# A convolution pass that makes five of every 32 gathered columns on the chip instead of four

## The chip, the cores and the metric

One core of one Trainium2 chip runs the whole program as a single launch. The metric is device time in microseconds, a median over several runs. All arithmetic of the model runs on the chip; the host only lays out the inputs.

## The reference

Four graph layers are applied in turn to 6250 nodes of 64 features and 200,000 edges sorted by destination. Each layer normalizes its input, computes a message per edge and sums the messages at the destination. The first layer is a hyperbolic convolution of three rounds, and it is the one that changes here:

```python
for i in range(3):
    ...
    ht = logmap0(h, c)
    msgs = edge_weight[:, None] * ht[edge_col]      # gather a row of 64 per edge
    agg = jax.ops.segment_sum(msgs, edge_row, num_segments=6250)
    ...
x = x + h
x = x + attention(layernorm(x)); x = x + mlp(layernorm(x)); x = x + attention(layernorm(x))
```

## The kernel before

Nodes lie in 49 tiles of 128 (T is 49). Edges are placed in order of their destination tile and cut into columns of 128 edges, one edge a partition. Two columns are a group of 256 edges, 16 groups are a block (BODY), and 49 blocks (NCH) hold all edges. A group on the border of two destination tiles is worked on once for each, so a pass has 832 items in 52 iterations of 16 (ITER), on 784 groups.

A convolution pass ("gcn", three of the six passes) needs, for each edge, the row of its source node. The rows lie in `table` in device memory. GpSimd gathers them by an indirect DMA of one column each, `area<-table,idx` (L561), into `G`, a ring of four blocks. SyncE waits for each group's landing, counts it in `rows_here` (L510), and loads the next indices (L501).

Of the 32 columns of a block the last four (ON_CHIP) are not gathered but made on the chip from the table, which is kept in SBUF as three bf16 parts (`table_parts`):

- VectorE puts the four columns' source indices into `chosen` (`choose`, L895).
- TensorE spreads them over all partitions (`spread`, L1856), and ScalarE subtracts each partition's own row number, which gives `code`, 128 x 512 in bf16 (`code_made`, L1671).
- For each of the 49 table tiles VectorE compares `code` with the tile's number (`tile_hots`, L904), a one-hot tile of 512 columns. The tiles go through a ring of SLOTS = 8 in the buffers that the profile calls OHT and V.
- TensorE multiplies each of the four one-hot blocks with the table tile's three parts, 192 columns (`rows_from_table`, L1868), summing over the 49 tiles in PSUM.
- VectorE adds the three parts and writes the rows into `G` (`take_rows`, L913), and signals `taken`.

The items themselves: VectorE makes two one-hot matrices weighted with the edge weights (`weighted_one_hot`, L874), TensorE multiplies them with the two columns of `G` (`sums`, L1846, four instructions), and VectorE adds the result to the sums of the destination tile (`add_up`, L974), one item later.

The order on each engine is the order in which the code is written; there is no scheduler. An iteration is 16 steps u. In step u VectorE does the one-hot tiles of the step (four: TILES_A_STEP), the weighted one-hots of item u, in steps 10 and 13 `choose` for the next block and `take_rows`, and then `add_up` of item u - 1. TensorE does the tile matmuls of the step, in step 13 the spread for the next block, and then the sums of item u. So tiles are made in steps 0 to 12, 49 being 12 x 4 + 1. `need_rows` lets VectorE wait for `rows_here` in one step of four. At the start of an iteration VectorE loads the iteration's schedule into registers (L420). In the first pass it also unpacks five blocks ahead what the later passes read (`unpack`), in the second it unpacks for the attention pass (`unpack_a`), both between two iterations; the third pass has neither. The last three iterations have no on-chip columns.

Waits that tie the loops together: a gather of block i waits until item (i - 1) x 16 + q is summed (`used`), and `take_rows` waits until all 49 tiles are multiplied (`tile_used`).

## Time and profile before

| | us |
|---|---|
| median of 3 runs | 13984.06 (13979.69 to 13986.72) |
| profiled execution | 13995.75 |
| its span | 13993.9 |

| engine | busy us | share of the span | instructions |
|---|---|---|---|
| TensorE matmuls (PE) | 9676.7 | 69% | 80168 |
| TensorE weight loads (PEld) | 9203.2 | 66% | 80169 |
| VectorE (DVE) | 9559.1 | 68% | 37878 |
| ScalarE (ACT) | 4250.1 | 30% | 12450 |
| GpSimd (POOL) | 10047.5 | 72% | 10294 |

The span is that of the program on the engines; the profiled execution's own time is 1.9 us more. The shares are averages over stages with different limits: sorting of the edges up to about 2320 us, the three convolution passes up to about 7750 us, then attention, MLP and attention. In the rows, L numbers are lines of the kernel; "idle before" is time an engine stood ahead of an instruction, and the name behind the arrow is what ended it; PEclk is the granted clock of TensorE, 1.00 for 2.4 GHz and 0.50 for 1.2 GHz.

### The profile page before, as it was taken

How to read it: one execution, taken by the hardware profiler on the slowest of the kernel's cores; microseconds unless marked ns; L12 is line 12 of the kernel's file. 1: busy time of each engine (PE TensorE's matmuls, PEld its weight loads, DVE VectorE, ACT ScalarE, POOL GpSimd, SP SyncE). 2: the span in 40 equal slices, each digit the busy share in tenths (PEclk: the TensorE clock that was granted, in tenths of full speed). 3: DMA queues.
4: the chain of work that ended last, by engine and by line, in shares of the span. 5: the costliest groups of instructions: out<-in, count | busy, mean ns of one | idle time of the engine just before them, and what ended most of it. 6: DMA issues, size and time to landing. Idle time of an engine off the chain costs nothing.

```text
span 13993.9 us, 350673 instructions
## 1 busy us (share of the span) xinstructions
PE 9676.7 (69%) x80168; PEld 9203.2 (66%) x80169; DVE 9559.1 (68%) x37878; ACT 4250.1 (30%) x12450; POOL 10047.5 (72%) x10294
## 2 busy tenths in 40 slices
PE   0000003777757777678887699999677777899999
PEld 0000002777757777677777699999566665899999
DVE  7881003777767888777766566666888888666666
ACT  1000000000000000000000466666577775566665
POOL 3777775777767777677777577777477776777776
PEclk9995556888868888788888555555788887555555
DMA  0110112333312222111111111111111111111111
GB/s 24 26 26 24 26 26 43 47 46 46 47 37 42 42 42 43 34 30 26 26 26 27 26 27 27 27 27 27 22 30 30 30 30 26 30 27 27 26 27 26
DMA packets 973490, 436.40 MB, mean 31 GB/s; under 512 B 731615, under 2 KB 819807, under 8 KB 972418
## 3 DMA queue, kind: packets, MB, share of 16 engines
q0 software_dynamic: 329280, 316.62, 12.4%
q10 hardware_dynamic: 520512, 70.69, 3.0%
q1 hardware_dynamic: 123522, 47.30, 1.4%
q14 instruction: 133, 1.09, 0.0%
q8 instruction: 43, 0.70, 0.0%
HBM read 382.81 MB, written 44.50 MB: 31 GB/s over the span
## 4 chain that ended last, share of the span: by engine, by line
PE 41%; POOL 22%; issue 15%; DVE 9%; DVEq 5%; ACT 5%; DMA 2%; ACTq 1%; POOLq 0%; SPq 0%
PE bank L1868 13%; POOL area L561 12%; POOL packed L539 10%; PE bank L1944 8%; PE bank L1936 7%; PE bank L1846 5%; PE bank L1927 4%; DVEq L420 3%; DMA area<-table,idx 2%; PE bank L1918 2%; PE bank L2029 1%; ACT OHT L1624 1%; ACT ZR L1615 1%; DVE area L608 1%; ACT ZR L1618 1%
## 5 line engine op out<-in xcount | busy, mean ns | idle before, releaser
L561 POOL DMA_INDIRECT area<-table,idx x8722 | 8513.1, 976 | 3195.0 <-issue 2405.5
L1868 PE MATMUL bank<-area,OHT 128*128 128x192 bf16 x14700 | 1961.2, 260 | 801.7 <-DVE OHT L904 801.7
L539 POOL DMA_INDIRECT packed<-area,slab_pos x1568 | 1534.2, 978 | 683.2 <-issue 495.4
L1671 ACT ACTIVATE OHB<-bank,const 128x512 bf16<-128x512 f32 x150 | 103.1, 687 | 6156.7 <-PE bank L1856 4919.2
L1868 PEld LDWEIGHTS bank<-area,OHT 128*128 128x128 bf16 x14700 | 1414.6, 111 | 836.5 <-DVE OHT L904 811.4
L1846 PE MATMUL bank<-area,OH 128*128 x9984 | 1620.5, 292 | 430.8 <-DVE ACC L974 350.2
L1868 PE MATMUL bank<-area,V 128*128 128x192 bf16 x14112 | 1878.2, 259 | 0.0
L874 DVE TENSOR_SCALAR OH<-const,DL,W 128x128 f32<-128x128 f32 x4992 | 1568.7, 363 | 314.7 <-SPq L510 239.6
L1846 PEld LDWEIGHTS bank<-area,OH 128*128 128x128 f32 x9984 | 1458.7, 212 | 492.0 <-issue 476.3
L1944 PE MATMUL bank<-ZR,OH 128*128 128x65 f32 x7040 | 1691.0, 419 | 64.0 <-DVE ZR L1180 63.3
L1944 PEld LDWEIGHTS bank<-ZR,OH 128*128 128x128 f32 x7040 | 1604.7, 333 | 93.1 <-issue 68.7
L1936 PEld LDWEIGHTS bank<-pair,OHT 128*128 128x128 f32 x7040 | 1606.4, 333 | 0.0
L1936 PE MATMUL bank<-pair,OHT 128*128 128x2 f32 x7040 | 1497.7, 335 | 0.0
L904 DVE TENSOR_SCALAR OHT<-OHB 128x512 bf16<-128x512 bf16 x3675 | 1124.4, 306 | 393.8 <-issue 381.0
L1868 PEld LDWEIGHTS bank<-area,V 128*128 128x128 bf16 x14112 | 1321.7, 104 | 15.2
L1579 ACT ACTIVATE V<-OHB,EL 128x128 f32<-128x128 bf16 x3520 | 1123.8, 390 | 119.4 <-DVE OHB L1127 60.0
L904 DVE TENSOR_SCALAR V<-OHB 128x512 bf16<-128x512 bf16 x3528 | 1068.0, 303 | 0.0
L1856 PE MATMUL bank<-const,chosen 128*128 128x128 f32 x1200 | 170.7, 286 | 1280.7 <-DVE chosen L624 1280.7
L1856 PEld LDWEIGHTS bank<-const,chosen 128*128 128x128 f32 x1200 | 149.7, 195 | 1281.3 <-DVE chosen L624 1281.3
L1587 ACT ACTIVATE OHT<-bank,const 128x512 f32<-128x512 f32 x880 | 605.3, 688 | 1199.9 <-PE bank L1918 1199.9
L974 DVE TENSOR_TENSOR ACC<-ACC,bank 128x64 f32 x2496 | 549.4, 220 | 570.6 <-PE bank L1846 507.8
L1927 PE MATMUL bank<-const,V 128*128 128x128 f32 x3520 | 931.1, 417 | 1.7 <-ACT V L1579 0.9
(318 smaller groups left out, 16064.5 us busy)
## 6 DMA issues: line engine op xcount, KB each, us to landing
area<-table,idx POOLq DMA_INDIRECT x8722, 2.4
area<-packed ACTq DMA_DIRECT2D x440, 64.0 KB
area<-packed ACTq DMA_DIRECT2D x832, 32.0 KB
area<-in_payload SPq DMA_DIRECT2D x98, 256.0 KB
packed<-area,slab_pos POOLq DMA_INDIRECT x1568
SRC<-area ACTq DMA_DIRECT2D x800, 1.0 KB
table<-area SPq DMA_DIRECT2D x6, 1690.0 KB, 5.4
idx<-SRC SPq DMA_DIRECT2D x588, 8.0 KB
```

What stands on the lines that cost most here:

```text
L539: pool.indirect_dma_start(out=packed_rows, out_offset=bass.IndirectOffsetOnAxis(ap=slab_pos[:, h, c:c + 1], axis=0), in_=slab[:, h, c, :], ...
L561: pool.indirect_dma_start(out=(GA if kind == ATT else G)[:, slot * 2 * BODY + 2 * q + c, :], out_offset=None, in_=table, in_offset=bass.In ...
L874: o = v.tensor_scalar(OH[:, q, c, :], iota, DL[:, at], W[:, at], ALU.is_equal, ALU.mult)
L904: v.tensor_scalar(tile_hot(tile), code, float(tile), None, ALU.is_equal).then_inc(tile_ready, 1)
L974: v.tensor_tensor(acc, acc, ps_a[r % 2][:, 0:D], ALU.add).then_inc(acc_done, 1)
L1579: o = a.activation(V_A[:, r % 2, c, :], OHB_A[:, q, c, :], ACT.Identity, scale=-BIG, bias=EL[:, r, c:c + 1])
L1587: a.activation(OHT_A[:, r % 2, :, :], ps_m[r % 2][:, :].rearrange("p (s c) -> p s c", s=CA), ACT.Identity, scale=-1.0, bias=ones[:, 0:1]). ...
L1846: o = pe.matmul(ps_a[r % 2][:, 0:w], OH[:, q, c, :], parts[c], start=c == 0, stop=c == 1)
L1868: o = pe.matmul(ps_rows[c // 2][:, c % 2 * 3 * D:(c % 2 + 1) * 3 * D], tile_hot(tile)[:, c * P:(c + 1) * P], table_parts[:, tile, :, :].re ...
L1927: o = pe.transpose(ps_x[r % 2][:, c * P:(c + 1) * P], V_A[:, r % 2, c, :], ident)
L1936: o = pe.matmul(ps_e[r % 2][:, 2 * c:2 * c + 2], OHT_A[:, r % 2, c, :], pair[:, r, :], start=True, stop=True)
L1944: o = pe.matmul(ps_a[r % 2][:, 0:ROW], OH_A[:, q, c, :], ZR_A[:, r % 2, c, :], start=c == 0, stop=c == CA - 1)
```

## The change

Five columns of a block are made on the chip instead of four. The fifth is the second column of group 13, whose first column is still gathered. So GpSimd issues 27 gathers a block instead of 28. A one-hot tile has 640 columns, the ring has six of them instead of eight, and a step takes five tiles (TILES_C) instead of four, so tiles are made in steps 0 to 9. Each tile is five matmuls, the fifth column's rows go to a third PSUM bank, and `take_rows` has a third reduction, of half the size, and moves from step 13 to step 11. ScalarE makes `code` by two instructions. `need_rows` waits in the steps 1, 5, 9 and 13 instead of 2, 6, 10 and 14, and SyncE counts group 13 after the on-chip rows are taken.

```diff
-ON_CHIP = 4
+ON_CHIP = 5
-SLOTS = 8
+SLOTS = 6
+TILES_C = 5
...
-        ps_code = bank[4]
+        ps_code = [bank[4][:, c * P:(c + 1) * P] for c in range(4)] + [bank[1][:, 0:P]]
...
+        def row_place(c):
+
+            return (2, 0) if c == 0 else ((c - 1) // 2, (c - 1) % 2 * 3 * D)
...
-            if u % 4 == 2 or (u == 0 and isinstance(i, int)):
-                eng.wait_ge(rows_here, (quad[(u + 2) // 4 if u else 0] & 1023) + (ROWS_BEFORE[n] + 1))
+            if u % 4 == 1 or (u == 0 and isinstance(i, int)):
+                eng.wait_ge(rows_here, (quad[(u + 3) // 4] & 1023) + (ROWS_BEFORE[n] + 1))
...
+                            if PLAN[n][0] == GCN and q == end - 1 and h == 1:
+                                sp.wait_ge(gathered[LANDS[n]][q], i * 16 + (landed(n) // 2 + 16))
+                                continue
...
+                    if PLAN[n][0] == GCN:
+                        sp.wait_ge(taken[2], i + (n * NCH + 1))
+                        sp.sem_inc(rows_here, 1)
...
-                            for c in range(2):
+                            for c in range(1 if kind == GCN and q == fetched(n) - 1 else 2):
...
-                    for tile in range(u * TILES_A_STEP, min((u + 1) * TILES_A_STEP, T)):
+                    for tile in range(u * TILES_C, min((u + 1) * TILES_C, T)):
                         need(v, tile_used, j + max(tile - SLOTS + 1, 0))
                         v.tensor_scalar(tile_hot(tile), code, float(tile), None, ALU.is_equal).then_inc(tile_ready, 1)
...
-                    for k in range(ON_CHIP // 2):
-                        q = BODY - ON_CHIP // 2 + k
+                    for k in range(2):
                         got = ps_rows[k][:, 0:6 * D].rearrange("p (s k c) -> p s c k", s=2, k=3)
-                        v.tensor_reduce(G[:, on_chip_col(i, q), 0:D], got, AX.X, ALU.add).then_inc(taken[k], 1)
+                        v.tensor_reduce(G[:, on_chip_col(i, BODY - 2 + k), 0:D], got, AX.X, ALU.add).then_inc(taken[k], 1)
+                    got = ps_rows[2][:, 0:3 * D].rearrange("p (s k c) -> p s c k", s=1, k=3)
+                    at = ds((i & (RING - 1)) * (2 * BODY) + (2 * BODY - ON_CHIP), 1)
+                    v.tensor_reduce(G[:, at, 0:D], got, AX.X, ALU.add).then_inc(taken[2], 1)
...
-                    if on_chip and u == 13:
+                    if on_chip and u == 11:
                         take_rows(i)
...
-                a.activation(code, ps_code[:, 0:ON_CHIP * P], ACT.Identity, bias=own_row).then_inc(code_ready, 1)
+                a.activation(code[:, 0:4 * P], bank[4][:, :], ACT.Identity, bias=own_row)
+                a.activation(code[:, 4 * P:5 * P], ps_code[4], ACT.Identity, bias=own_row).then_inc(code_ready, 1)
...
-                    for tile in range(u * TILES_A_STEP, min((u + 1) * TILES_A_STEP, T)):
+                    for tile in range(u * TILES_C, min((u + 1) * TILES_C, T)):
                         pe.wait_ge(tile_ready, i * T + (n * NCH * T + tile + 1))
                         for c in range(ON_CHIP):
-                            o = pe.matmul(ps_rows[c // 2][:, c % 2 * 3 * D:(c % 2 + 1) * 3 * D],
+                            k, at = row_place(c)
+                            o = pe.matmul(ps_rows[k][:, at:at + 3 * D],
                                           tile_hot(tile)[:, c * P:(c + 1) * P],
                                           table_parts[:, tile, :, :].rearrange("p k c -> p (k c)"),
```

On TensorE, before, the last tile of an iteration (step 12) is followed by the sums of item 12 (L1846) and the spread of four columns (L1856); REGISTER_ALU and ISA rows are waits, registers and settings:

```order
L1866 REGISTER_ALU
L1868 MATMUL bank<-area,OHT 128x192 x4
L1885 REGISTER_ALU
L1846 REGISTER_ALU
L1846 ISA
L1846 MATMUL bank<-area,OH 128x64
L1846 ISA
L1846 MATMUL bank<-area,OH 128x64
L1853 REGISTER_ALU
L102 REGISTER_ALU
L1856 MATMUL bank<-const,chosen 128x128 x4
```

On TensorE of the change, the last tile (step 9, L1883) is followed by the sums of item 9 and then of item 10 (L1860), with no tile between them:

```order
L1883 MATMUL bank<-area,OHT 128x192 x5
L1900 REGISTER_ALU
L1860 REGISTER_ALU
L1860 ISA
L1860 MATMUL bank<-area,OH 128x64
L1860 ISA
L1860 MATMUL bank<-area,OH 128x64
L1900 REGISTER_ALU
L1860 REGISTER_ALU
L1860 ISA
L1860 MATMUL bank<-area,OH 128x64
```

The sums of items 10 to 12 have moved behind the last tile; the spread, now of five columns, still comes after item 12.

On VectorE, before, the reductions of the on-chip rows (L913) stand in step 13, behind that step's weighted one-hots (L874) and the add-up (L974) of item 11:

```order
L974 TENSOR_TENSOR ACC<-ACC,bank 128x64
L874 ISA
L874 TENSOR_SCALAR OH<-const,DL,W 128x128
L874 ISA
L874 TENSOR_SCALAR OH<-const,DL,W 128x128
L908 REGISTER_ALU
L913 REGISTER_ALU
L913 ISA
L913 TENSOR_REDUCE area<-bank 128x2x64
L913 ISA
L913 TENSOR_REDUCE area<-bank 128x2x64
```

On VectorE of the change, they (L923, L926) stand in step 11, behind the weighted one-hots (L885) of item 11 and ahead of the add-up (L987) of item 10:

```order
L885 TENSOR_SCALAR OH<-const,DL,W 128x128
L919 REGISTER_ALU
L923 REGISTER_ALU
L923 ISA
L923 TENSOR_REDUCE area<-bank 128x2x64
L923 ISA
L923 TENSOR_REDUCE area<-bank 128x2x64
L926 ISA
L926 TENSOR_REDUCE area<-bank 128x64
L987 ISA
L987 TENSOR_TENSOR ACC<-ACC,bank 128x64
```

A third reduction is added and the group has moved two items ahead, with four items' one-hots and add-ups behind it instead of two.

## Rows read from the trace of the kernel before

**Rows 1.** Group of gathers in the second pass: instructions, busy us and mean ns, idle before

```profile
L561 POOL DMA_INDIRECT area<-table,idx x1363 | 1320.0, 968 | 415.5 <-issue 378.3 <-PE bank L1846 36.3 <-DMA idx<-SRC 0.9
```

**Rows 2.** Page, part 5, the costliest groups: all gathers, and the making of column codes

```profile
L561 POOL DMA_INDIRECT area<-table,idx x8722 | 8513.1, 976 | 3195.0 <-issue 2405.5
L1671 ACT ACTIVATE OHB<-bank,const 128x512 bf16<-128x512 f32 x150 | 103.1, 687 | 6156.7 <-PE bank L1856 4919.2
```

**Rows 3.** Chain of waits, one iteration of the second pass: start us, us, what

```profile
4980.07 2.74 PE bank L1868 x16
4982.81 0.70 PE bank L1846 x4
4983.52 1.32 PE bank L1868 x16
4984.84 0.42 PE bank L1846 x4
5014.21 2.74 PE bank L1868 x16
```

**Rows 4.** Chain of waits of the whole program: first tile matmuls of three iterations

```profile
2325.46 2.74 PE bank L1868 x16
4192.09 2.74 PE bank L1868 x16
6052.70 2.74 PE bank L1868 x16
```

**Rows 5.** Timeline of TensorE, the last sums of the three passes: start us, us, what

```profile
4072.11 1.96 PE L1846 MATMUL bank<-area,OH 128*128 x8 [0.54 <-DVE ACC L974]
5907.58 1.96 PE L1846 MATMUL bank<-area,OH 128*128 x8 [0.54 <-DVE ACC L974]
7738.53 1.97 PE L1846 MATMUL bank<-area,OH 128*128 x8 [0.54 <-DVE ACC L974]
```

**Rows 6.** Waits of TensorE in the second pass: us in total, times, longest us

```profile
PE bank L1868 <- DVE OHT L904: 347.1, 47, 7.6
```

**Rows 7.** Waits of VectorE in the third pass, 44 iterations

```profile
DVE OH L874 <- SPq L510: 136.2, 58, 4.9
```

**Rows 8.** Timeline of TensorE, end of a run in the second pass, and sums without tiles

```profile
5002.07 0.58 PE L1846 MATMUL bank<-area,OH 128*128 x4
5003.24 1.11 PE L1856 MATMUL bank<-const,chosen 128*128 128x128 f32 x8
...
5865.67 1.96 PE L1846 MATMUL bank<-area,OH 128*128 x8 [0.82 <-DVE ACC L974]
```

**Rows 9.** Windows (PE, PEld, DVE, ACT, POOL busy; PEclk): run of tiles; iterations without

```profile
4983.30:5007.20 23.90, 22.75 (x250) 22.35 (x249) 21.00 (x88) 0.69 (x1) 18.42 (x19) 1.00 0.15 27
5834.00:5909.50 75.50, 47.99 (x192) 43.05 (x192) 43.95 (x173) 0.00 (x0) 34.24 (x37) 0.50 0.12 25
```

**Rows 10.** Timeline of VectorE, tail and boundary of that iteration, [idle before <-releaser]

```profile
5002.85 0.22 DVE L974 TENSOR_TENSOR ACC<-ACC,bank 128x64 f32 x1 [0.80 <-PE bank L1846]
5003.03 0.62 DVE L874 TENSOR_SCALAR OH<-const,DL,W 128x128 f32<-128x128 f32 x2
5003.58 1.02 DVE L913 TENSOR_REDUCE area<-bank 128x384 f32 x2
...
5006.34 0.22 DVE L974 TENSOR_TENSOR ACC<-ACC,bank 128x64 f32 x1 [0.45 <-PE bank L1846]
...
5013.86 0.29 DVE L904 TENSOR_SCALAR OHT<-OHB 128x512 bf16<-128x512 bf16 x1 [2.49 <-issue]
```

**Rows 11.** Timeline of VectorE, a boundary of the first and of the third pass

```profile
3197.15 0.22 DVE L974 TENSOR_TENSOR ACC<-ACC,bank 128x64 f32 x1 [0.45 <-PE bank L1846]
...
3202.92 0.29 DVE L904 TENSOR_SCALAR OHT<-OHB 128x512 bf16<-128x512 bf16 x1 [2.40 <-issue]
...
6996.42 0.22 DVE L974 TENSOR_TENSOR ACC<-ACC,bank 128x64 f32 x1 [0.89 <-PE bank L1846]
6999.53 0.29 DVE L904 TENSOR_SCALAR OHT<-OHB 128x512 bf16<-128x512 bf16 x1 [2.88 <-issue]
```

More of the change, by code:

```diff
@@ L346, in build @@
         tile_ready, tile_used = sem("tile_ready"), sem("tile_used")
-        taken = [sem(f"taken{k}") for k in range(ON_CHIP // 2)]
+        taken = [sem(f"taken{k}") for k in range(3)]
         GCN, ATT, MLP = "gcn", "att", "mlp"
@@ L1249, in _ @@
             words_of = sched[0:1, WORD_OF, LAG:LAG + P * SCHED].rearrange("a (n f) -> a n f", f=4)
-            v.tensor_scalar(quads[0:1, :], words_of[:, :, 1], 1023, None, ALU.bitwise_and).then_inc(quads_made, 1)
+            v.tensor_scalar(quads[0:1, :], words_of[:, :, 0], 1023, None, ALU.bitwise_and).then_inc(quads_made, 1)
             v.wait_ge(quads_made, 1)
@@ L1855, in spread @@
                     for c in range(ON_CHIP):
-                        o = pe.matmul(ps_code[:, c * P:(c + 1) * P], chosen[:, c:c + 1].to_broadcast([P, P]), ident,
+                        o = pe.matmul(ps_code[c], chosen[:, c:c + 1].to_broadcast([P, P]), ident,
                                       start=True, stop=True)
@@ L1862, in rows_from_table @@
                     if u == 0:
-                        for k in range(ON_CHIP // 2):
+                        for k in range(3):
                             need(pe, taken[k], i + n * NCH)
-                    for tile in range(u * TILES_A_STEP, min((u + 1) * TILES_A_STEP, T)):
+                    for tile in range(u * TILES_C, min((u + 1) * TILES_C, T)):
                         pe.wait_ge(tile_ready, i * T + (n * NCH * T + tile + 1))
                         for c in range(ON_CHIP):
-                            o = pe.matmul(ps_rows[c // 2][:, c % 2 * 3 * D:(c % 2 + 1) * 3 * D],
+                            k, at = row_place(c)
+                            o = pe.matmul(ps_rows[k][:, at:at + 3 * D],
                                           tile_hot(tile)[:, c * P:(c + 1) * P],
                                           table_parts[:, tile, :, :].rearrange("p k c -> p (k c)"),
-                                          start=tile == 0 and c % 2 == 0, stop=tile == T - 1 and c % 2 == 1)
+                                          start=tile == 0 and at == 0, stop=tile == T - 1 and (k == 2 or at > 0))
                         o.then_inc(tile_used, 1)
```

## The prediction

> **What bounds the kernel now.** I read the page for the shares, the windows of the three convolution passes, the group of gathers, the chain of the whole program for the starts of the passes, and then one iteration of the second pass row by row. Only the three convolution passes change. Each has 52 iterations of 16 items; the on-chip rows belong to the first 49.
>
> Two loops run side by side in a pass, and the reader is to see both. GpSimd issues 28 gathers for each of the 49 blocks of groups, and in the second pass it never waits: 1363 gathers take 968 ns each, with 415.5 us of idle before them that is 0.30 us of issue each [rows 1]. So a gather costs 1.27 us (the whole kernel's mean is 976 ns [rows 2], so I use 1.28), and a pass is 28 x 49 x 1.28 = 1756 us of gathers. The other loop is that of TensorE and VectorE. In the second pass its iteration starts at 4980.07 and again at 5014.21, which is 34.14 us [rows 3]; from 4192.09 to the end of the last sums at 5909.54 (5907.58 + 1.96) the pass takes 1717.45 us [rows 4, 5], and 48 x 34.14 = 1638.7 leaves 78.7 us for the three iterations without on-chip rows. TensorE waits for VectorE's tiles there 47 times, once an iteration and for 7 us, so at the start of one and nowhere else in its run of tiles [rows 6]. In the third pass VectorE waits 136.2 us in 44 iterations for rows that SyncE reports late [rows 7]: there the gathers set the pace. So in the second pass the two loops are about even, and in the first and third the compute loop has some us an iteration in hand.
>
> What an iteration consists of: 12 steps of 16 tile matmuls and 4 sum matmuls (1.32 + 0.42 us, [rows 3]), the first at low clock (2.74 + 0.70), then a 49th tile and item 12. At 5003.24 this run ends and the column codes are spread [rows 8]. The run is at a granted clock of 1.00, the 2.4 GHz level, from 4983.3 to 5007.2 [rows 9]. Then comes a tail in which items 13, 14 and 15 and the reductions of the on-chip rows go back and forth between VectorE and TensorE, up to the add-up at 5006.34, and then a boundary up to the next first tile at 5013.86: 7.52 us, of unpacking and register loads [rows 10]. The boundary is 3.11 us in the third pass (6996.42 to 6999.53) and 5.77 us in the first (3197.15 to 3202.92) [rows 11]. So without waits for rows an iteration of the third pass takes 34.14 - 7.52 + 3.11 = 29.7 us, and one of the first 34.14 - 7.52 + 5.77 = 32.4 us.
>
> **The change part by part.** *Gathers.* One of 28 goes: 49 x 1.28 = 63 us less of GpSimd in a pass, and its DMA with it. A block of gathers then takes 34.6 us; as 52 iterations eat 49 blocks, gathers alone would allow 34.6 x 49 / 52 = 32.6 us an iteration, where 28 allow 33.8.
>
> *TensorE's run.* 49 more tile matmuls an iteration at 1.32 / 16 = 0.0825 us: +4.04 us. The run has ten steps (nine of 25 matmuls, one of 20) instead of 12 and a bit, so the sums of items 10, 11 and 12 (3 x 0.42 = 1.26 us) leave it: +2.78 us net. The stretch at low clock at its start I leave as it is.
>
> *VectorE inside the run.* A step on TensorE is now 25 x 0.0825 + 0.42 = 2.48 us. A tile of 640 columns instead of 512 costs VectorE between nothing and a quarter more than the 0.29 us of [rows 10]; five at 0.36 us, two one-hots (0.55) and an add-up (0.18) are at most 2.5 us, and less since neighbours overlap. With six slots the fifth tile of a step may be written only when TensorE has used the fourth of the step before; it is not needed until 1.6 us into the next step. So I take nothing here. Without that cover it is a rival below.
>
> *The tail, which is what is late next.* It now has six items, 10 to 15, instead of three, and three reductions instead of two. They are not behind tile matmuls any more. Durations: an add-up 0.18 (5002.85 to 5003.03), two weighted one-hots 0.55 (to 5003.58), a reduction 1.02 / 2 = 0.51; the third has half the elements, somewhere between 0 and 0.51, I take 0.3 [rows 10]. A set of sums takes 0.58 us and reaches VectorE 0.20 us after (5002.07 + 0.58 to 5002.85) [rows 8, 10]. From the end of the run, at zero: VectorE adds up item 9 (0.2 to 0.38), makes the one-hots of 11 (to 0.93), reduces (1.32, to 2.25), adds up 10 (2.43), one-hots of 12 (2.98), adds up 11 (3.16). TensorE gets item 12 at 3.2 and then, ahead of item 13, the spread of five columns: 8 instructions take 1.11 now [rows 8], 10 take 1.4, so to 5.0; item 13 is done at 5.5. VectorE adds it up from 5.7 to 5.9, makes the one-hots of 15 (6.4) and starts the add-up of 14, after which the boundary begins. The same point is 2.94 us behind the run now: a set of sums is done 0.16 us after the next may start (0.58 against 0.42), so from 5003.40 to 5006.34. So the tail grows by 3.5 us, the iteration by 2.8 + 3.5 = **6.3 us**, if TensorE stays at the high clock.
>
> It may not: where only sums run, without tiles, the clock is 0.50, the 1.2 GHz level, over 75 us [rows 9], and two sets of sums take 1.96 us there instead of about 1 [rows 8]. At that level item 12, the spread and item 13 of the chain above take 0.4 + 1.2 + 0.5 us more: +**8.4 us**. In the tail of now the high clock lasts to its end; the longer tail begins right behind the run in the same way and empties later. I take 7.0, a third of the way.
>
> *What is beside the path.* Choosing five columns stays at item 10. The reductions move from item 13 to 11. The wait for rows moves by one item at the same spacing. SyncE gets one more wait and the same count of signals; a row of block i is asked for an iteration after its reductions, except in the first three or so iterations of a pass, where it is asked for two items later. ScalarE makes the code in two instructions instead of one (0 to 0.69 us more by the first one's length, [rows 2]); it is done about 1.5 us behind the spread, 7 us into a tail that with the shortest boundary lasts 9.5, so the register loads hide it; without them it would cost up to 0.7 us.
>
> *Gather speed.* In the second pass, where 49 tiles an iteration are made on VectorE beside them, a gather takes 968 ns; the mean of all 8722, more than half of which belong to the other passes, is 976 [rows 1, 2]. The tiles have not slowed them. The Trainium skill (SBUF — State Buffer, "Who interferes with whom") says that a VectorE instruction in its two-port modes locks GpSimd out of a shared port for its whole length, which speaks against 25% longer tiles. By that rule each of the 49 tiles of an iteration would add its 0.3 us to the gathers, 15 us an iteration; the trace does not agree.
>
> **The sum**, against the profiled execution of 13995.75 us (11.7 above the median). First pass: from 2325.46 to 4074.07 it takes 1748.6 us [rows 4, 5]. After: 49 x (32.4 + 7.0) and for the three last iterations 78.7 less three unpackings (3 x 4.41, the difference of the boundaries), 65.5: 1996, **+247**. Second: 48 x 7.0 = **+336**; its first iteration waits for the first gathers either way. Third, from its third iteration at 6052.70 to 7740.50: 1687.8 [rows 4, 5]; after 47 x 36.7 + 65.5 = 1790, **+103**. Together +686: 14682, and 11.7 less for a median is **14670 us**. In the first and third pass part of the loss is paid by the slack that gathers leave now, which the numbers from start to end contain.
>
> With 6.3 the sum is 213 + 302 + 70 = +585 (14569), with 8.4 it is 316 + 403 + 168 = +887 (14871). Where hand-overs overlap better than my chain has them by 0.5 us, 70 us less: 14500. Range 14500 to 14890.
>
> **The rivals.**
> - *The gathers stay the bound* (faster). Then three passes lose 63 us each: 13984 - 189 = 13795. For it: GpSimd never waits now [rows 1]. Against: it needs an iteration under 32.6 us in all three passes, so growth of at most 0.2 us in the first, and the second, at 34.14 already, would have to shrink; without the second it is 13858. Chance 0.07; it ends on the fast side only if growth is below about 1 us.
> - *Only TensorE's extra work counts* and the three items stay hidden: +2.8 us. First pass 49 x 35.2 + 65.5 (+42), second +134, third at the gathers' 32.6 (-60): about 14100. For it: items 13 to 15 cost only 1 us each now. Against: nothing stands in front of items 10 to 12 to hide them. Chance 0.07.
> - *The ring of six starves TensorE.* If each step waits for the last tile (0.2 of signal and 0.29 of tile), ten steps cost 5 us more in 146 iterations: +730, about 15400. Against: TensorE has no such wait with eight slots and shorter steps [rows 6], and six still hold one step and a tile. Chance 0.05.
> - *Gathers stand still while a tile is made*, by 0.3 us for each of 49 tiles: 34.6 + 14.7 = 49.3 us a block, 49.3 x 147 = 7250 us for the three passes instead of 5270, about 15960. Against: gathers beside tiles are no longer than the others [rows 1, 2]. Chance 0.01. This is the rule of the Trainium skill that is named above.
>
> **Chances.** The forecast, slower inside the range, 0.8; the others as above. A change under 0.2% (28 us, about what a measurement of this kernel can tell) needs the growth to fall between the first two rivals: 0.02, taken from the second. So faster 0.07, same 0.02, slower 0.91.
>
> **What would show it.** Right: iterations of about 41, 39 and 37 us in the second, first and third pass; GpSimd waiting for TensorE's sums in all three; no wait of VectorE for rows in the third; a run of ten steps of 2.48 us and a tail of 6.4 to 8.5 us. Wrong: TensorE waiting for tiles inside the run (the ring), gathers with no wait and iterations under 34 us (the first rival), or a step of the run that isn't 2.48 us.

## The result and the profile after

| | kernel before | changed kernel |
| --- | --- | --- |
| median time | 13983.46 us (13975.23 to 13986.72, 8 runs) | 14667.39 us (14664.31 to 14675.28, 8 runs) |
| span of the profiled execution | 13993.9 us | 14662.7 us |
| mean granted clock of TensorE | 0.716 | 0.732 |

The changed kernel is **slower by 4.9%**: ratio 1.0491, 95% interval 1.0479 to 1.0502. 14670 us were forecast.

First, where the time went by stage. These are TensorE's last sums of the three convolution passes in the changed kernel (start us, us, what), the answer to [rows 5]:

```profile
4298.91 1.11 PE L1860 MATMUL bank<-area,OH 128*128 x4 [0.24 <-DVE OH L885]
...
6463.71 1.11 PE L1860 MATMUL bank<-area,OH 128*128 x4 [0.37 <-DVE OH L885]
...
8399.48 1.11 PE L1860 MATMUL bank<-area,OH 128*128 x4 [0.23 <-DVE OH L885]
```

The ends are 4300.02, 6464.82 and 8400.59. From end to end the passes are longer than in [rows 5] by 226 us (the first), 2164.8 - 1835.5 = 329 us (the second) and 1935.8 - 1831.0 = 105 us (the third): 660 of the 669 us between the two spans. The remaining 9 us lie in the passes that the change doesn't touch.

Who waits for whom has turned round. GpSimd's waits for sums, first in the kernel before (4200 to 5700 us), then in a window of each pass of the changed kernel (2700 to 4200, 4450 to 6340, 6700 to 8290 us; us in total, times, longest us):

```profile
POOL area L561 <- PE bank L1846: 31.1, 102, 0.3
...
POOL area L572 <- PE bank L1860: 232.1, 127, 6.7
...
POOL area L572 <- PE bank L1860: 372.9, 143, 7.6
...
POOL area L572 <- PE bank L1860: 143.0, 135, 3.7
```

The gathers themselves, in the second of these windows (busy us, mean ns, idle before), next to [rows 1]:

```profile
L572 POOL DMA_INDIRECT area<-table,idx x1247 | 1180.9, 947 | 709.5 <-PE bank L1860 372.9 <-issue 336.6
```

The 36.3 us of [rows 1] that are put down to sums are gaps of at most 0.3 us each, as long as the others between two gathers. Now the gaps are up to 7.6 us long, together 8.1 us an iteration in the second pass (372.9 in 46). VectorE's waits in the third pass say the same from the other side:

```profile
DVE ACC L987 <- PE bank L1860: 146.2, 193, 1.7
DVE OHT L915 <- issue: 123.0, 43, 2.9
DVE V L915 <- PE bank L1883: 17.3, 45, 0.5
DVE OHT L915 <- PE bank L1883: 9.8, 39, 0.4
```

The wait for rows (SPq) of [rows 7], 136.2 us, is gone. The two last rows are the ring of six: VectorE waits for a free slot, 27 us in 43 iterations. TensorE pays nothing for it. Its waits in the second pass (us in total, times, longest us), next to [rows 6]:

```profile
PE bank L1883 <- DVE OHT L915: 316.6, 46, 7.1
PE bank L1860 <- DVE ACC L987: 88.3, 93, 1.3
PE bank L1860 <- DVE OH L885: 43.4, 47, 1.0
```

It waits for a tile once an iteration, at the start, as before. The two rows of sums (L1860) that wait for VectorE's add-ups and one-hots are the longer tail: in the kernel before TensorE waits 35.6 us for add-ups in its second pass (4192 to 5799 us), and not for one-hots.

One iteration of the second pass on the chain of waits (start us, us, what), which answers to [rows 3]:

```profile
4997.79 4.18 PE bank L1883 x25
5001.97 0.72 PE bank L1860 x4
5002.69 2.06 PE bank L1883 x25
5005.18 2.06 PE bank L1883 x25
...
5038.86 4.18 PE bank L1883 x25
```

5038.86 - 4997.79 = 41.07 us instead of 34.14. A step of the run is 2.49 us (5002.69 to 5005.18). The median distance between first tiles is 39.2, 41.0 and 36.8 us in the three passes.

The tail, on TensorE (start us, us, what), answering to [rows 8]:

```profile
5146.93 1.03 PE L1860 MATMUL bank<-area,OH 128*128 x8
5148.90 0.65 PE L1860 MATMUL bank<-area,OH 128*128 x4 [0.94 <-DVE OH L885]
5150.66 0.65 PE L1860 MATMUL bank<-area,OH 128*128 x4 [1.11 <-DVE ACC L987]
5151.15 1.33 PE L1870 MATMUL bank<-const,chosen 128*128 128x128 f32 x10
5152.32 1.06 PE L1860 MATMUL bank<-area,OH 128*128 x8
```

and the same on VectorE, answering to [rows 10]:

```profile
5147.70 0.22 DVE L987 TENSOR_TENSOR ACC<-ACC,bank 128x64 f32 x1 [1.21 <-PE bank L1860]
5147.89 0.76 DVE L885 TENSOR_SCALAR OH<-const,DL,W 128x128 f32<-128x128 f32 x2
5148.44 1.02 DVE L923 TENSOR_REDUCE area<-bank 128x384 f32 x2
...
5149.37 0.35 DVE L926 TENSOR_REDUCE area<-bank 128x192 f32 x1
5149.64 0.21 DVE L987 TENSOR_TENSOR ACC<-ACC,bank 128x64 f32 x1
...
5153.77 0.21 DVE L987 TENSOR_TENSOR ACC<-ACC,bank 128x64 f32 x1
...
5161.09 0.33 DVE L915 TENSOR_SCALAR OHT<-OHB 128x640 bf16<-128x640 bf16 x1 [2.49 <-issue]
```

The first row of TensorE holds the sums of items 9 and 10. Item 9's are done at about 5147.51 (5146.93 + 0.58), the add-up of item 14 starts at 5153.77: the tail is 6.3 us, where it was 2.94. The third reduction takes 0.27 us (5149.37 to 5149.64).

Last, the clock. Windows of the changed kernel (start and end us, length; PE, PEld, DVE, ACT, POOL busy us; PEclk, DMA share, GB/s): the first step of a run, and the rest of the iteration up to the tail's end, next to [rows 9]:

```profile
5121.40:5125.40 4.00, 4.00 (x26) 3.84 (x25) 2.78 (x11) 0.00 (x0) 0.00 (x0) 0.50 0.03 5
5125.50:5154.00 28.50, 25.84 (x287) 25.43 (x285) 23.95 (x86) 0.94 (x2) 20.90 (x23) 1.00 0.14 25
```

In this iteration the tail is at 1.00 (2.4 GHz) to its end. The first step of a run, behind 7 us in which TensorE did nothing, is at 0.50 (1.2 GHz), and it is a longer step now: 25 matmuls in 4.18 us against 16 in 2.74.

One iteration does not stand for all three passes. Here are the spreads of two neighbouring iterations of the third pass, on TensorE:

```profile
7007.57 1.33 PE L1870 MATMUL bank<-const,chosen 128*128 128x128 f32 x10
...
7043.10 1.94 PE L1870 MATMUL bank<-const,chosen 128*128 128x128 f32 x10
```

The second spread takes 1.94 us, as the clock falls to 0.50 within it. By the trace's clock records the tail falls to the low level in 23 of the first 48 iterations of the first pass and in 24 of the third's, and in the second pass in the first iteration alone. A tail that falls is 0.8 us (first pass) to 1.0 us (third) longer. The run ahead of it is 0.8 us shorter, with 1.6 us less at the low level at its start, so that the iteration as a whole differs by only 0.2 us.

### The profile page after: what moved, and what is told of

Read it like the earlier page. It is cut to its first block, busy times and chain, and to the rows that moved or that the text cites. A ratio compares the mean times of both kernels' runs of the same rounds, so it can differ in the third digit from the quotient of the medians.

```text
span 14662.7 us, 366455 instructions
## 1 busy us (share of the span) xinstructions
PE 10401.1 (71%) x87671; PEld 9897.8 (68%) x87672; DVE 10105.0 (69%) x38025; ACT 4286.4 (29%) x12600; POOL 9839.1 (67%) x10147
## 4 chain that ended last, share of the span: by engine, by line
PE 50%; POOL 16%; issue 12%; DVE 10%; DVEq 6%; ACT 4%; ACTq 1%; DMA 1%; POOLq 0%; SPq 0%
PE bank L1883 22%; POOL packed L550 10%; PE bank L1959 7%; PE bank L1860 6%; PE bank L1951 6%; POOL area L572 6%; PE bank L1942 3%; DVEq L425 3%; PE bank L1933 2%; PE bank L1870 1%; PE bank L2044 1%; ACT OHT L1637 1%; ACT ZR L1628 1%; DVE OH L885 1%; DVE ACC L987 1%
## 5 line engine op out<-in xcount | busy, mean ns | idle before, releaser
L572 POOL DMA_INDIRECT area<-table,idx x8575 | 8306.3, 969 | 4084.3 <-issue 2332.5
L1883 PE MATMUL bank<-area,OHT 128*128 128x192 bf16 x18375 | 2289.9, 259 | 707.1 <-DVE OHT L915 707.1
L1883 PEld LDWEIGHTS bank<-area,OHT 128*128 128x128 bf16 x18375 | 1700.8, 105 | 747.5 <-DVE OHT L915 717.8
L1883 PE MATMUL bank<-area,V 128*128 128x192 bf16 x17640 | 2166.5, 257 | 0.0
L1860 PE MATMUL bank<-area,OH 128*128 x9984 | 1607.4, 294 | 465.3 <-DVE ACC L987 300.3
L1860 PEld LDWEIGHTS bank<-area,OH 128*128 128x128 f32 x9984 | 1445.1, 212 | 547.1 <-issue 544.1
L1883 PEld LDWEIGHTS bank<-area,V 128*128 128x128 bf16 x17640 | 1639.5, 105 | 15.0
L885 DVE TENSOR_SCALAR OH<-const,DL,W 128x128 f32<-128x128 f32 x4992 | 1556.5, 358 | 73.7 <-issue 33.4
L915 DVE TENSOR_SCALAR OHT<-OHB 128x640 bf16<-128x640 bf16 x3675 | 1235.3, 336 | 523.7 <-issue 381.2
L915 DVE TENSOR_SCALAR V<-OHB 128x640 bf16<-128x640 bf16 x3528 | 1202.6, 341 | 139.2 <-PE bank L1883 68.7
L1870 PE MATMUL bank<-const,chosen 128*128 128x128 f32 x1500 | 224.3, 302 | 1278.3 <-DVE chosen L635 1278.3
L1870 PEld LDWEIGHTS bank<-const,chosen 128*128 128x128 f32 x1500 | 198.4, 207 | 1278.9 <-DVE chosen L635 1278.9
L987 DVE TENSOR_TENSOR ACC<-ACC,bank 128x64 f32 x2496 | 547.7, 219 | 653.1 <-PE bank L1860 551.6
```

What stands on the lines that cost most here:

```text
L572: pool.indirect_dma_start(out=(GA if kind == ATT else G)[:, slot * 2 * BODY + 2 * q + c, :], out_offset=None, in_=table, in_offset=bass.In ...
L885: o = v.tensor_scalar(OH[:, q, c, :], iota, DL[:, at], W[:, at], ALU.is_equal, ALU.mult)
L915: v.tensor_scalar(tile_hot(tile), code, float(tile), None, ALU.is_equal).then_inc(tile_ready, 1)
L987: v.tensor_tensor(acc, acc, ps_a[r % 2][:, 0:D], ALU.add).then_inc(acc_done, 1)
L1860: o = pe.matmul(ps_a[r % 2][:, 0:w], OH[:, q, c, :], parts[c], start=c == 0, stop=c == 1)
L1883: o = pe.matmul(ps_rows[k][:, at:at + 3 * D], tile_hot(tile)[:, c * P:(c + 1) * P], table_parts[:, tile, :, :].rearrange("p k c -> p (k c) ...
```

## The experiments

The theory: the fifth column lengthens TensorE's run, the items 10 to 12 lose the tile matmuls that stood beside them, the compute loop becomes the bound in all three passes, and the gather that is saved is worth nothing. The rivals put the loss on the ring of six, on VectorE's longer tiles, or on the gathers.

**The ring alone.** In the kernel before:

```
-SLOTS = 8
+SLOTS = 6
```

> The kernel before with a ring of six one-hot tiles instead of eight, nothing else. Theory (the loss is TensorE's fifth column plus items 10 to 12 that lose their cover): no change, 13984 us within 0.2%, since TensorE waits for a tile only once an iteration, at its start. Rival (the smaller ring starves TensorE or holds VectorE up): slower, by at least 1 us an iteration of the second pass, +50 us, up to +240 us if every one of 12 steps waits 0.4 us.

14012.78 us, ratio 1.0020 (1.0011 to 1.0029). 29 us more, but not in the passes that use the ring: their last sums end at 7738.87 us against 7740.50 [rows 5]. The time lies behind them, in code that the edit leaves alone: from there to the end of the span it is 6281 us instead of 6253. The 1568 gathers of the last attention pass, in this kernel (busy us, mean ns, idle before):

```profile
L561 POOL DMA_INDIRECT area<-table,idx x1568 | 1552.6, 990 | 563.5 <-issue 469.6 <-DMA idx<-SRC 86.0 <-DVE ZR L1180 7.9
```

are busy for 1529.0 us at 975 ns in the kernel before. The ring of six costs the convolutions nothing at four tiles a step; why those gathers take 990 ns stays open.

**Eight slots in the changed kernel**, two more tiles of 640 columns in free room of the one-hot buffer:

```
-SLOTS = 6
+SLOTS = 8
```

> The changed kernel with eight slots again (two more tiles of 640 columns in free room of the one-hot buffer). Theory: no change, 14667 us within 0.3%. Rival (six slots hold TensorE up at five tiles a step): faster, by 0.5 us or more an iteration, below 14600 us.

14679.27 us, ratio 1.0497 (1.0482 to 1.0511); the iteration of the second pass keeps its 41.0 us. With five tiles a step too the ring is no part of the loss.

**Four tiles a step in the changed kernel:**

```
-TILES_C = 5
+TILES_C = 4
...
+                    if on_chip and u == 13:
+                        take_rows(i)
                     if live(0):
                         weighted_one_hot(g, u, i, u % 8, quad)
...
-                    if on_chip and u == 11:
-                        take_rows(i)
```

> The changed kernel with four tiles a step instead of five, and the reductions in item 13 again, ahead of its one-hots. Theory: the tail has three items again, so an iteration keeps only the fifth column (+4.0), the third reduction (+0.3) and a longer stretch at low clock (+0.4): about 37, 39 and 34.4 us in the three passes, 2.1 us less than the changed kernel in some 144 iterations, 14365 us. Rival (the step is without effect, the fifth column alone made it slow): 14667 us as the changed kernel. Rival (the step of five is what costs, the column is hidden): below 14050 us.

14388.4 us, ratio 1.0289 (1.0274 to 1.0305): 279 of the 302 us expected. The medians are 37.5, 39.7 and 34.2 us (in the second pass 38.6 and 39.9 alternate). TensorE's starts of two neighbouring runs there:

```profile
5044.11 0.98 PE L1883 MATMUL bank<-area,OHT 128*128 128x192 bf16 x5 [6.93 <-DVE OHT L915]
...
5083.99 0.98 PE L1883 MATMUL bank<-area,OHT 128*128 128x192 bf16 x5 [6.75 <-DVE OHT L915]
```

They are 39.88 us apart. So the loss has two parts. The column by itself costs 405 us, and five tiles a step cost 279 on top of it, by taking away the cover of items 10 to 12: from the last tile to the last add-up ahead of the boundary it is 3.9 us here, in the mean of the second pass, and 6.7 in the changed kernel. The edit also puts the reductions ahead of item 13's one-hots, where the kernel before has them behind, so the 405 hold that order too. In the last variant below, whose second pass has four columns and this order, that pass is 27 us longer than in the kernel before.

**Five tiles a step in the kernel before**, with four columns and eight slots:

```
+TILES_C = 5
...
-                    for tile in range(u * TILES_A_STEP, min((u + 1) * TILES_A_STEP, T)):
+                    for tile in range(u * TILES_C, min((u + 1) * TILES_C, T)):
...
-                    if on_chip and u == 13:
+                    if on_chip and u == 11:
                         take_rows(i)
```

> The kernel before (four columns, ring of eight) with five tiles a step and the reductions in item 11. Theory: the tail gains three items (+3.1 us), the run loses their sums (-1.3), the low-clock stretch has more tiles (+0.3): +2.1 us an iteration. In the second pass that is +100 us, in the first 34.5 us against a gather pace of 33.8, +8 to +30 us, in the third nothing as the gathers hide it: 14095 us. Rival (tiles a step cost nothing): 13984 us. Rival (only the step costs): about 14600 us.

14126.68 us, ratio 1.0102 (1.0087 to 1.0118). The loss is in the second pass, as expected, but it is larger: that pass is 159 us longer from last sums to last sums, while the first and third are 13 and 12 us shorter, which neither theory expects. They are shorter at their very end. From the last run of tiles to the last sums these two passes take 102.6 and 105.9 us instead of 130.7 and 131.3: VectorE waits for rows there 37 us in the kernel before, but 3.5 and 7.2 here, as the gathers are ahead of the slower loop. Up to that run the two passes are 15 and 13 us longer. A tail of the second pass on TensorE, and the run behind it:

```profile
4953.91 1.11 PE L1847 MATMUL bank<-area,OH 128*128 x4 [0.83 <-DVE ACC L975]
4954.81 2.02 PE L1857 MATMUL bank<-const,chosen 128*128 128x128 f32 x8
4956.63 1.81 PE L1847 MATMUL bank<-area,OH 128*128 x8
...
4966.49 0.82 PE L1869 MATMUL bank<-area,OHT 128*128 128x192 bf16 x4 [6.57 <-DVE OHT L905]
...
5004.51 0.82 PE L1869 MATMUL bank<-area,OHT 128*128 128x192 bf16 x4 [6.33 <-DVE OHT L905]
```

The spread of eight takes 2.02 us instead of the 1.11 of [rows 8], and sums 1.11 instead of 0.58: here the longer tail does end at 1.2 GHz. Iterations of 38.0 and 38.6 us alternate with some of 36.0, the 2 us that were expected; those of 36.0 are the ones whose tail keeps the high clock. This is the case that the prediction weighed for the changed kernel. There it occurs in the first and third pass, and not in the second.

**TensorE or VectorE in the run.** Two kernels, each with one engine's fifth column taken out. First, TensorE's matmuls of the fifth column:

```
-                        for c in range(ON_CHIP):
+                        for c in range(1, ON_CHIP):
                             k, at = row_place(c)
...
-                    got = ps_rows[2][:, 0:3 * D].rearrange("p (s k c) -> p s c k", s=1, k=3)
+                    got = ps_rows[1][:, 0:3 * D].rearrange("p (s k c) -> p s c k", s=1, k=3)
```

> The changed kernel in which TensorE leaves out the matmuls of the fifth column (its row is taken from another column's sums instead, so that one row of 32 is another one than asked for); tiles of 640 columns, five a step, ring and gathers stay. Theory (TensorE's 25 matmuls set a step of 2.48 us, VectorE is busy 16.48 of 18.90 us in the run and is next): steps fall to between 2.07 us (TensorE) and 2.16 us (VectorE), and the low-clock step gets 0.4 us shorter: 3 to 4 us less an iteration, 144 iterations, 14090 to 14240 us. Rival (VectorE's longer tiles or the ring set the step): 14667 us.

14128.77 us (14098.95 to 14165.39), ratio 1.0107 (1.0090 to 1.0123). Its steps on the chain of waits (start us, us, what):

```profile
5018.21 1.65 PE bank L1883 x20
5019.86 0.42 PE bank L1860 x4
5020.28 1.65 PE bank L1883 x20
```

are 2.07 us: TensorE's pace again, with VectorE's tiles of 640 columns below it. Second, VectorE's fifth column:

```
-                        v.tensor_scalar(tile_hot(tile), code, float(tile), None, ALU.is_equal).then_inc(tile_ready, 1)
+                        v.tensor_scalar(tile_hot(tile)[:, 0:4 * P], code[:, 0:4 * P], float(tile), None, ALU.is_equal).then_inc(tile_ready, 1)
...
-                                          tile_hot(tile)[:, c * P:(c + 1) * P],
+                                          tile_hot(tile)[:, c % 4 * P:(c % 4 + 1) * P],
```

> The changed kernel in which VectorE makes tiles of 512 columns and TensorE reads the first block of a tile twice, all 25 matmuls of a step as before (the fifth column's row becomes that of the first). Theory (TensorE sets the step): no change, 14667 us within 0.3%. Rival (VectorE's longer tiles set it): 49 tiles x 0.03 to 0.06 us, 1.5 to 3 us an iteration, 14240 to 14450 us.

14662.99 us, ratio 1.0481 (1.0464 to 1.0498): no change. VectorE's longer tiles cost nothing.

**28 gathers again:**

```
-                            for c in range(1 if kind == GCN and q == fetched(n) - 1 else 2):
+                            for c in range(2):
                                 j = 2 * q - BODY * h + c
+                                spare = kind == GCN and q == fetched(n) - 1 and c == 1
                                 pool.indirect_dma_start(
-                                    out=(GA if kind == ATT else G)[:, slot * 2 * BODY + 2 * q + c, :], out_offset=None, in_=table,
+                                    out=spare_row if spare else (GA if kind == ATT else G)[:, slot * 2 * BODY + 2 * q + c, :], out_offset=None, in_=table,
```

> The changed kernel that issues 28 gathers a block again: the 28th fetches its rows into a spare tile that nobody reads, the fifth column is still made on chip. GpSimd then needs 33.8 us an iteration instead of 32.6. Theory (the compute loop is the bound at 39.2, 41.0 and 36.8 us an iteration in all three passes, so the gather saved is worth nothing): no change, 14667 us within 0.3%, and GpSimd's waits for TensorE's sums get shorter by about 1.2 us an iteration. Rival (gathers, their DMA or SyncE's counting still set some of the time): slower, by up to 63 us a pass, 14730 to 14860 us.

14669.84 us, ratio 1.0491 (1.0477 to 1.0505). GpSimd's waits in the second pass, in the window in which the changed kernel has 372.9 us:

```profile
POOL area L574 <- PE bank L1862: 314.6, 145, 6.4
```

58 us less in 46 iterations, 1.27 us each: the additional gather eats exactly so much of the waiting, and nothing else moves.

**The clock at a run's start.** The changed kernel, with fillers in the time in which TensorE stands idle:

```
+                        if on_chip and u == BODY - 1:
+                            for _ in range({0: 44, 1: 60, 2: 20}[n]):
+                                pe.matmul(bank[0][:, 0:3 * D], ident_b[:, :], table_parts[:, 0, :, :].rearrange("p k c -> p (k c)"),
+                                          start=True, stop=True)
```

> The changed kernel with filler matmuls on TensorE after the sums of an iteration's last item (128x192 bf16 into an unused bank: 44, 60 and 20 of them in the three passes, 0.0825 us each at the high clock, about as long as TensorE idles there). They read and write nothing that the result uses. Theory (the run starts at the 1.2 GHz level for 4.7 us because TensorE stood idle before it, and that stretch costs 2.3 us): iterations of 37, 38.7 and 34.5 us, 2.3 us less in 144 iterations, about 14340 us. Rival (the level at the start of a run has another cause, or the longer tail alone is the loss): iterations as they are, 14667 us; if fillers run at the low level they end too late and it is slower, up to 15000 us.

14555.21 us, ratio 1.0410 (1.0394 to 1.0426): 112 us less than the changed kernel, a third of what was expected. TensorE in two iterations that follow each other (start us, us, what):

```profile
5148.30 1.76 PE L1870 MATMUL bank<-const,chosen 128*128 128x128 f32 x10
...
5152.11 1.11 PE L1860 MATMUL bank<-area,OH 128*128 x4 [0.45 <-DVE ACC L987]
5153.01 6.50 PE L1905 MATMUL bank<-area,ident_b 128*128 128x192 bf16 x60
5160.01 0.58 PE L1883 MATMUL bank<-area,OHT 128*128 128x192 bf16 x5 [0.50 <-DVE V L915]
...
5188.19 1.33 PE L1870 MATMUL bank<-const,chosen 128*128 128x128 f32 x10
...
5191.67 5.11 PE L1905 MATMUL bank<-area,ident_b 128*128 128x192 bf16 x60
5198.51 0.59 PE L1883 MATMUL bank<-area,OHT 128*128 128x192 bf16 x5 [1.72 <-DVE OHT L915]
```

The runs begin at the high clock (0.58 us for five matmuls instead of 0.98 to 1.01), so the idle time ahead of a run is what lowers it. But in 27 of 47 iterations of the second pass, as the first one here, the tail now falls to the low level (the spread 1.76, sums 1.11, the fillers themselves 6.50 instead of 5.11), and part of the gain goes back: 38.7 and 39.9 us alternate where it was 41.0. In the first and third pass the same happens: the time at the low level in a mean iteration's tail grows from 1.3 to 4.0 us and from 1.5 to 3.2.

The same fillers in the kernel before:

> The kernel before with the same filler matmuls. Theory (in the second pass compute, 34.1 us, stands just above the gathers' 33.8, in the other passes below them): the compute loop drops to about 32.5, the second pass stops at the gathers' pace, 0.3 us less in 48 iterations, the other two passes unchanged: 13968 us, 16 less, 0.1%. Rival (gathers do not bind at 33.8): the second pass gains 1.6 us an iteration, 13905 us. Rival (fillers come too late or hold something up): slower.

14007.0 us, ratio 1.0018 (1.0009 to 1.0027). The second pass keeps 34.1 us an iteration: the fillers end 2.4 us ahead of the run, and it starts at the low level all the same. The first and third pass are 4 and 12 us longer. Nothing is gained, and what the gathers' pace would have allowed was not reached.

**Five columns where gathers are the bound.** Four columns in the first two passes, five in the third, four tiles a step, fillers ahead of the runs of the second and third pass:

```
+COLS_OF = [4, 4, 5]
-TILES_C = 5
+TILES_C = 4
...
-                        for c in range(ON_CHIP):
+                        for c in range(COLS_OF[n]):
...
+                            for _ in range({0: 0, 1: 60, 2: 20}[n]):
```

> Five columns on chip in the third pass alone, four in the first two; four tiles a step in all three, reductions in item 13 ahead of its one-hots; filler matmuls ahead of an iteration in the second (60) and third (20) pass. Theory: with four tiles a step and five columns the third pass took 34.2 us an iteration; fillers take 2 us off, so it falls to the gathers' pace of 27 gathers, 32.6 us: 1.2 us less in 47 iterations, 56 us; the second pass gains the 16 us of the fillers: 13984 - 72 = 13910 us. Rival (a saved gather is worth nothing in any pass): about 13970 us. Rival (the fifth column costs more than the fillers give back): above 14000 us.

13954.27 us, ratio 0.9980 (0.9971 to 0.9989): 29 us less, which as a total says little, as the ring alone moved it by as much in code that it doesn't touch. The third pass, from end to end, takes 1770.7 us instead of 1831.0:

```profile
5907.77 1.11 PE L1866 MATMUL bank<-area,OH 128*128 x4 [0.37 <-DVE OH L886]
...
7678.42 1.11 PE L1866 MATMUL bank<-area,OH 128*128 x4 [0.37 <-DVE OH L886]
```

That is the 60 us of a pass that runs 27 gathers a block instead of 28, the only place where the saved gather was worth that much. The gathers set the pace here: GpSimd's longest wait for sums in that pass is 0.3 us. The fillers alone do not give the gain, as with 28 gathers and the same fillers the third pass was 12 us longer; without fillers, in the kernel with five columns and four tiles a step, it was 11 us shorter. Part of the 60 is lost behind the convolution passes, where this kernel takes 18 us more, with the gathers of the last attention pass at 990 ns as with the ring alone. Without the second pass's fillers, and with 24 instead of 20 in the third:

```
-                            for _ in range({0: 0, 1: 60, 2: 20}[n]):
+                            for _ in range({0: 0, 1: 0, 2: 24}[n]):
```

> As the kernel with five columns in the third pass alone, but with filler matmuls in that pass only (24 instead of 20) and none in the second. Theory: the third pass keeps its 60 us, the second goes back by the 5 us that it had gained: 13925 us where the last attention pass takes 2006 us as in the kernel before, 13950 us where it takes 2029 us as in most variants. Rival (the second pass's fillers carried the gain): 13984 us.

13995.06 us, ratio 1.0003 (0.9994 to 1.0012), a miss on two counts. The second pass is 27 us longer than in the kernel before: its iterations take 34.2 to 36 us, where they took 33 to 35 with fillers. The reductions ahead of item 13's one-hots are the likely reason, which no run shows by itself. And in the third pass only 45 us are left of the 60; on TensorE there

```profile
6717.39 3.44 PE L1913 MATMUL bank<-area,ident_b 128*128 128x192 bf16 x24
6720.62 0.98 PE L1891 MATMUL bank<-area,OHT 128*128 128x192 bf16 x5
```

24 fillers that ran into the low level take 3.44 us (20 at the high one took 1.81), the run starts right behind them, late, and low.

## Why the prediction was right, and where its terms were off

- **What bounds the kernel.** As forecast, the compute loop took over in all three passes; GpSimd waits for sums in each, the third pass has no wait for rows left, and 28 gathers instead of 27 change nothing.
- **TensorE's run, +2.8 us.** The steps behind the first are 2.49 us (2.48 were forecast), and with TensorE's fifth matmul taken out they are 2.07. But the sentence "The stretch at low clock at its start I leave as it is" failed: that stretch is one step, and the step has 25 matmuls now. It takes 4.18 + 0.72 = 4.90 us where a step at the high level takes 2.48, so the low level costs 2.4 us; before, 2.74 + 0.70 = 3.44 against 1.74 [rows 3], 1.7 us. That is +0.7 us in the second pass.
- **The tail, +3.5 us at the high clock.** 6.3 us measured in a tail at the high clock, 6.4 forecast; four tiles a step give 279 us of the loss back.
- **The tail's clock, +0.7 as a third of the way to +8.4.** In the second pass this term was wrong: the granted clock is 1.00 to the tail's end in every iteration but the first. There the amount was right by luck, as the first step's 0.7 us, which was left out, has the same size: +7.0 was forecast, and 6.8 to 6.9 came, as 2.8 + 0.7 + 3.3. In the first and third pass the mechanism is there, in about half of the tails, by 0.8 to 1.0 us each. But the low stretch at the run's start is then shorter by as much, so the two losses share one price, where the prediction charged the one and left the other out.
- **The passes.** +247, +336 and +103 were forecast, +226, +329 and +105 came. The first was the furthest off: 39.2 us an iteration instead of 39.4 are 9 us, and two iterations more than I counted run without unpacking, at 36.5 us, which is another 5; the rest I can't place.
- **What was put at nothing** was nothing: the ring of six (27 us of VectorE's waits, none of TensorE's), VectorE's tiles, ScalarE's second activation (0.36 us, done at 5153.56, 7.5 us ahead of the next tile).
- **Gather speed.** A gather takes 947 ns in the second pass beside tiles of 640 columns (1247 gathers, 1180.9 us), and 948 in the variant with tiles of 512 and all else the same; so longer tiles do not lengthen gathers here. That tiles do not slow them at all, as the prediction read from the means of whole passes, was too coarse. In the kernel before (4300 to 5790 us) the gathers with no tile begun within 2.5 us of their start take 949 ns in the mean, the others 972; with five tiles a step there it is 950 and 997, in the changed kernel 957 and 949. A rule of the Trainium skill (SBUF — State Buffer, "Who interferes with whom") says that a VectorE instruction in its two-port modes keeps GpSimd from a shared port for the whole instruction. These 23 and 47 ns a gather are far below the 0.3 us a tile of that rival, and no run here shows whether they come from that port.

That the two effects do not seem to add has its reason in the tail's clock. In the second pass the column alone makes a mean iteration 5.1 us longer. The step alone makes it 2.0 us longer where the tail keeps the high clock (36.1 us) and 4.3 where it falls (38.4), which is 3.3 for the pass. Both together make it 6.8 longer with tails that stay high, against 5.1 + 2.0.

What stays open: which iterations' tails keep the high clock and which don't, and why a run's start stays low for longer in one iteration than in the next; the runs show only that neighbouring iterations of one kernel differ by 1.3 us (four tiles a step) to 2.6 us (five in the kernel before).

## What to carry to other kernels

Count, before moving work from a queue to a compute loop, which of the two sets the pace in each pass: a gather saved was worth its 1.2 us an iteration only in the one pass where compute had room for the work that replaced it. Work that is packed into fewer, longer steps uncovers what stood beside the steps that are dropped, and the end of an iteration, where two engines pass one item back and forth, pays its full latency for each. A clock that falls in the idle time between iterations is paid for by the first step behind it: the nine matmuls that were added to that step cost 1.44 us (4.18 against 2.74), where nine at the high clock cost 0.74. And a clock that was read in one iteration has to be looked for in the others, of every pass, before a term is called right or wrong by it.

## What the hardware showed beyond that

- The same 1568 gathers of the last attention pass take 975 ns in the kernel before and 990 ns in the kernel with the smaller ring and in that with five columns in the third pass alone, some 24 us of GpSimd's time, though no edit touches their code. From the end of the third pass to the end of the span these two kernels take 28 and 18 us more. Variants that differ by 0.2% have to be compared by pass, not by total.
- Keeping TensorE busy between iterations raises its clock at the start of a run, but not for free: the same fillers took 5.11 us in one iteration and 6.50 in the next, and fillers that end 2.4 us ahead of a run do nothing for its clock in the second pass of the kernel before.
